# Weights loaded as fp32 and cast on chip, and own places for the second and third block of xT

**Profiler page.** The page is one execution under the profiler, slowest core; times in us unless marked ns, Lnnn a source line. Parts: engine busy times, 40 slices in busy tenths (PEclk is TensorE's granted clock), DMA queues, the critical chain, the costliest instruction groups (busy, mean ns, idle before and its releaser), DMA issues.

```text
span 1918.0 us, 39301 instructions; the slowest of 8 cores (1872.5 to 1918.0 us)
## 1 busy us (share of the span) xinstructions
PE 1598.8 (83%) x16832; PEld 909.5 (47%) x16832; DVE 1113.7 (58%) x2259; ACT 963.8 (50%) x1395; POOL 517.7 (27%) x897
## 2 busy tenths in 40 slices
PE   4797699999997989789997989789997989766634
PEld 1454366556553645445553645446553645344200
DVE  1453344577654565687654556687555555775645
ACT  0243366557674825256674835346685846145500
POOL 1042213121303053530303035440302124720037
PEclk8899799985999999975999999985999999956855
DMA  9399975243738599843647499953556578867787
GB/s 167 65 146 134 170 108 121 41 143 134 215 133 246 164 264 303 259 155 134 173 168 200 175 240 320 262 178 135 139 187 202 208 246 290 283 222 257 294 275 308
DMA packets 110255, 377.06 MB, mean 197 GB/s; under 512 B 9600, under 2 KB 30208, under 8 KB 105344
## 3 DMA queue, kind: packets, MB, share of 16 engines
q1 hardware_dynamic: 69952, 270.73, 43.5%
q0 software_dynamic: 40128, 103.82, 23.5%
HBM read 281.19 MB, written 148.90 MB: 224 GB/s over the span
## 4 chain that ended last, share of the span: by engine, by line
PE 60%; DMA 21%; DVE 8%; POOL 3%; ACT 3%; issue 3%; another core or an unknown queue 1%; SPq 1%; POOLq 0%; DVEq 0%; ACTq 0%
PE X L444 11%; PE S L416 9%; PE X L519 9%; PE X L343 9%; PE X L640 7%; DMA rp_scratch<-rpn 6%; PE S L669 4%; DMA xTb<-xT 3%; DMA rpe<-rp_scratch 3%; PE X L751 3%; DMA xw<-x 2%; DMA w_q<-wq 2%; DVE pTn L463 2%; PE X L366 2%; DMA rpl<-rp_scratch 1%
## 5 line engine op out<-in xcount | busy, mean ns | idle before, releaser
L423 ACT ACTIVATE pr<-S 128x1024 bf16<-128x1024 f32 (+2 forms) x640 | 564.0, 901 | 419.9 <-PE S L416 414.6
L444 PE MATMUL X<-vS,pr 128*128 128x129 bf16 x4352 | 364.6, 221 | 23.4 <-DVE pTn L463 22.9
L444 PEld LDWEIGHTS X<-vS,pr 128*128 128x128 bf16 x4352 | 287.1, 98 | 144.7 <-DVE pTn L463 52.9
L416 PE MATMUL S<-qT,kT 128*128 128x512 bf16 (+3 forms) x1280 | 345.2, 352 | 3.4 <-ACT pr L423 1.6
L519 PE MATMUL X<-w_o,atT 128*128 128x512 bf16 x992 | 238.7, 388 | 22.8 <-DVE xw L526 15.2
L330 ACT CAST rpn<-X 128x512 bf16<-128x512 f32 x280 | 162.0, 589 | 154.7 <-PE X L751 114.3
L343 PE MATMUL X<-xTb,w_q 128*128 128x512 bf16 x992 | 236.0, 384 | 4.3 <-ACT atT L330 2.6
L659 ACT CAST gq<-X 128x512 bf16<-128x512 f32 x256 | 148.3, 586 | 121.6 <-PE X L640 101.7
L659 DVE CAST gq<-X 128x512 bf16<-128x512 f32 x256 | 172.9, 689 | 58.1 <-PE X L640 37.5
L640 PE MATMUL X<-pmt,x2b 32*128 32x128 bf16 x2048 | 157.7, 300 | 20.1 <-DVE gq L659 6.7
L350 DVE SCALAR_TENSOR_TENSOR qT<-X,bq_s,pe_s 128x512 bf16<-128x512 f32 x124 | 92.9, 749 | 137.1 <-PE X L343 136.9
(11 more groups left out here) (108 smaller groups left out, 1864.9 us busy)
## 6 DMA issues: line engine op xcount, KB each, us to landing
rp_scratch<-rpn SPq DMA_DIRECT2D x64, 1024.0 KB, 6.3
rpe<-rp_scratch SPq DMA_DIRECT2D x56, 1024.0 KB, 14.1
xw<-x SPq DMA_DIRECT2D x64, 512.0 KB, 5.6
w1s<-cw SPq DMA_DIRECT2D x32, 1024.0 KB, 5.9
x_scratch<-xw POOLq DMA_DIRECT2D x60, 512.0 KB, 7.4
x2f<-x_scratch SPq DMA_DIRECT2D x52, 512.0 KB, 7.9
y<-x2f POOLq DMA_DIRECT2D x52, 512.0 KB, 8.7
w2s<-cw SPq DMA_DIRECT2D x48, 512.0 KB, 4.5
```

The source lines that it names most:

```text
L416: t = P.pe(lambda e, kc=kc, q0=q0, col=col, w=w, slot=slot: e.matmul(S[sl][:, col: col + w], kT[slot][:, (kc % 4) * 128: (kc % 4) * 128 + ...
L423: ex = P.act(lambda e: e.activation(out=pr[pl][:, 0: width], in_=S[sl][:, 0: width], func=AF.Exp, bias=-CSHIFT, scale=SCALE), [pr_free[pl] ...
L444: t = P.pe(lambda e, kc=kc, q0=q0, col=col, sub=sub, c0=c0, slot=slot: e.matmul(PV[sub // 2][:, c0: c0 + 129], pr[pl][:, col + sub * 128 - ...
```

**Timings so far.**

| what | before |
|---|---|
| time, median of 3 runs | 1914.29 us (1913.11 to 1946.68) |
| the profiled execution's own time | 1919.52 us |
| its span, slowest core (core 3) | 1918.0 us |
| spans of the 8 cores | 1872.5 to 1918.0 us |
| busy: TensorE, VectorE, ScalarE, GpSimd | 83%, 58%, 50%, 27% |
| DMA by GpSimd's queue (software) | 103.82 MB, 23.5% of 16 engines' span |
| DMA by the hardware queue | 270.73 MB, 43.5% of 16 engines' span |
| `x2b<-xw` on GpSimd, 128x1024 fp32 to bf16 | 1201 ns each |
| DMA busy share, 150 to 200 us and 200 to 250 us (core 3) | 0.98 and 0.99 |

**Reference program.**

```python
q = x @ Wq + bq + pe;  k, v = split(x @ Wkv + bkv);  k = k + pe      # x: 32 sequences x 2048 x 1024
attn = softmax(causal(q @ k.T / sqrt(128))) @ v
x = layernorm(x + attn @ Wo)
logits = grouped(x) @ Wc + bc + tie          # groups of 32 tokens, 128 experts
perm = (logits == max over the 32 tokens)
inner = relu(permuted @ W1 + b1)             # 128 experts, 1024 -> 32
x = layernorm(x + scatter(inner @ W2 + b2))  # 32 -> 1024
```

**Change tried.**

- The first xT, w_kv, w_q, w_o, w_c and b2 are loaded as fp32 into places that nothing uses yet, by SyncE's queue (w_kv by ScalarE's), and cast to bf16 by ScalarE, VectorE or GpSimd, whichever the model at build time has free first. w_o is loaded once w_q has been cast out of the same place. The small constants are issued after the first loads.
- The second and third block of xT have places of their own, and the second of `pe` as well, so these loads wait for no matmul. They and all later blocks of xT still use the casting DMA of GpSimd's queue.
- The expert weights go in 32 pieces of 128x2048: fp32 into one of four places, a cast by GpSimd, a bf16 store to `cw1` or `cw2`. Load and store are in SyncE's queue. A piece may be taken up from 0.4 of block 0 on (before: 0.8), once w_o, w_c and b2 are cast and its place is free.

```diff
@@ -231,6 +231,18 @@
     x2f = [at(f"x2f{i}", [128, 1024], F32, U + (40, 44, 32, 36)[i] * KB) for i in range(4)]
 
 
+    pe_1 = at("pe_1", [128, 512], F32, PM)
+    st_x = at("st_x", [128, 4096], F32, XB)
+    st_q = at("st_q", [128, 8192], F32, U)
+    st_kv = at("st_kv", [128, 2048], F32, U + 32 * KB)
+    st_c = at("st_c", [128, 1024], F32, U + 40 * KB)
+    st_b = at("st_b", [128, 1024], F32, U + 44 * KB)
+    st_o = at("st_o", [128, 8192], F32, U)
+    st_w = [at(f"st_w{i}", [128, 2048], F32, U + i * 8 * KB) for i in range(4)]
+    st_n = [at(f"st_n{i}", [128, 2048], BF16, U + 32 * KB + i * 4 * KB) for i in range(4)]
+    xTa = [xTb, at("xT1", [128, CH * 512], BF16, XB + 16 * KB), at("xT2", [128, CH * 512], BF16, XB + 24 * KB)]
+
+
...
@@ -252,11 +264,8 @@
     const_tok = {}
 
     def load(dst, src, key, eng="sync"):
-        const_tok[key] = P.dma(eng, dst, src, "c_" + key)
-
-    for dst, src, key in [(bq, dbq, "bq"), (bk, dbk, "bk"), (bvb, dbvb, "bvb"), (bc, dbc, "bc"), (b1, db1, "b1"),
-                          (tie, dtie, "tie"), (ident, dident, "ident"), (tri, dtri, "tri")]:
-        load(dst, src, key)
+        const_tok[key] = P.dma(eng, dst, src, "c_" + key, size=32768)
+
     P.pool(lambda e: e.memset(mhalf, -0.5))
     mhalf_tok = (OWN["gpsimd"], 1)
     ones_tok = None
...
@@ -285,30 +294,102 @@
 
     def load_pe(n):
         qb = n % NQB
-        pe_tok[n] = P.dma("sync", pe_s, dpe[:, qb * 512: qb * 512 + 512], "d_pe", [pe_free.get(n - 1)], size=262144)
+        pe_tok[n] = P.dma("sync", pe_of(n), dpe[:, qb * 512: qb * 512 + 512], "d_pe1" if n == 1 else "d_pe",
+                          [pe_free[0 if n == 2 else n - 1]] if n > 1 else (), size=262144)
+
+    def pe_of(n):
+        return pe_1 if n == 1 else pe_s
+
+    def xbuf(n):
+        return xTa[n] if n < 3 else xTb
 
     def load_xT(n):
         s, qb = divmod(n, NQB)
         src = dxT[s].rearrange("(c p) t -> p c t", p=128)[:, :, qb * 512: qb * 512 + 512]
-        xT_tok[n] = P.dma("gpsimd", xTb.rearrange("p (c t) -> p c t", c=CH), src, "d_xT", [qkv_done.get(n - 1)],
-                          size=2097152)
-
-    load_pe(0)
-    load_xT(0)
-    load(w_kv, dwkv, "wkv", "gpsimd")
+        xT_tok[n] = [P.dma("gpsimd", xbuf(n).rearrange("p (c t) -> p c t", c=CH), src,
+                           f"d_xT{n}" if n < 3 else "d_xT", [qkv_done[0 if n == 3 else n - 1]] if n > 2 else (),
+                           size=2097152)]
+
+    def cast_any(dst, src, after, cols):
+
+        t0 = P.at(after)
+        done = [(max(P.clock[e], t0) + 0.15 + cols * c, e)
+                for e, c in (("scalar", 0.0008), ("vector", 0.00105), ("gpsimd", 0.00117))]
+        cost, e = min(done)
+        cost -= max(P.clock[e], t0)
+        if e == "scalar":
+            return P.act(lambda e: e.copy(dst, src), after, cost=cost)
+        return (P.dve if e == "vector" else P.pool)(lambda e: e.tensor_copy(dst, src), after, cost=cost)
+
+
+    staged = {}
+    x0 = dxT[0].rearrange("(c p) t -> p c t", p=128)
+    for i in range(2):
+        staged[f"x{i}"] = P.dma("sync", st_x[:, i * 2048: i * 2048 + 2048].rearrange("p (c t) -> p c t", c=4),
+                                x0[:, 4 * i: 4 * i + 4, 0: 512], f"c_x{i}", size=1048576)
+        if i == 0:
+            staged["kv"] = P.dma("scalar", st_kv, dwkv, "c_kv", size=1048576)
     for i in range(4):
-        load(view(w_q, i * 256, (1024, CH), (1, 256)),
-             bass.AP(dwq.tensor, dwq.offset + i * 256, [[CH * 1024, 128], [1024, CH], [1, 256]]), f"wq{i}", "gpsimd")
-    load(w_o, dwo, "wo", "gpsimd")
-    load(w_c, dwc, "wc", "gpsimd")
-    load(b2, db2, "b2", "gpsimd")
-    cast1, cast2 = [None] * 8, [None] * 16
-
-    def cast_piece(i, after):
-        if i < 8:
-            cast1[i] = P.dma("gpsimd", cw1[i], dw1[i], "d_cw1", [after])
-        else:
-            cast2[i - 8] = P.dma("gpsimd", cw2[i - 8], dw2[i - 8], "d_cw2", [after])
+        staged[f"q{i}"] = P.dma("sync", st_q[:, i * 2048: i * 2048 + 2048].rearrange("p (c t) -> p c t", c=8),
+                                bass.AP(dwq.tensor, dwq.offset + i * 256, [[CH * 1024, 128], [1024, CH], [1, 256]]),
+                                f"c_q{i}", size=1048576)
+        if i == 0:
+            load_pe(0)
+            load_pe(1)
+            for dst, src, key in [(bq, dbq, "bq"), (bk, dbk, "bk"), (bvb, dbvb, "bvb"), (bc, dbc, "bc"), (b1, db1, "b1"),
+                                  (tie, dtie, "tie"), (ident, dident, "ident"), (tri, dtri, "tri")]:
+                load(dst, src, key)
+    load_xT(1)
+    xT_tok[0] = [cast_any(xTb[:, i * 2048: i * 2048 + 2048], st_x[:, i * 2048: i * 2048 + 2048],
+                          [staged[f"x{i}"]], 2048) for i in range(2)]
+    const_tok["wkv"] = cast_any(w_kv, st_kv, [staged["kv"]], 2048)
+    for i in range(4):
+        const_tok[f"wq{i}"] = cast_any(view(w_q, i * 256, (1024, CH), (1, 256)), view(st_q, i * 2048, (256, CH), (1, 256)),
+                                       [staged[f"q{i}"]], 2048)
+    load_xT(2)
+    staged["c"] = P.dma("sync", st_c, dwc, "c_c")
+    staged["b"] = P.dma("sync", st_b, db2, "c_b")
+
+    def load_wo():
+        for i in range(4):
+            sl = slice(i * 2048, i * 2048 + 2048)
+            staged[f"o{i}"] = P.dma("sync", st_o[:, sl], dwo[:, sl], f"c_o{i}", [const_tok[f"wq{i}"]], size=1048576)
+            when_reached([staged[f"o{i}"]], lambda i=i, sl=sl: wo_tok.append(
+                cast_any(w_o[:, sl], st_o[:, sl], [staged[f"o{i}"]], 2048)))
+
+        def small():
+            const_tok["wc"] = cast_any(w_c, st_c, [staged["c"]], 1024)
+            const_tok["b2"] = cast_any(b2, st_b, [staged["b"]], 1024)
+        when_reached(list(staged.values()), small)
+
+    wo_tok = []
+
+
+    cast1, cast2 = [None] * 16, [None] * 16
+    stage_free, narrow_free, stage_open = [None] * 4, [None] * 4, [True] * 4
+
+    def cast_piece(i):
+        k = i % 4
+        stage_open[k] = False
+        src = dw1[i // 2][:, i % 2 * 2048: i % 2 * 2048 + 2048] if i < 16 else dw2[i - 16]
+        dst = cw1[i // 2][:, i % 2 * 2048: i % 2 * 2048 + 2048] if i < 16 else cw2[i - 16]
+        first = wo_tok + [const_tok["wkv"], const_tok["wc"], const_tok["b2"]]
+        got = P.dma("sync", st_w[k], src, f"d_cl{k}", [stage_free[k]] + (first if i < 4 else []), size=1048576)
+
+        def cast():
+            t = P.pool(lambda e: e.tensor_copy(st_n[k], st_w[k]),
+                       [got, narrow_free[k]] + (first if i < 4 else []), cost=2.4)
+            stage_free[k] = t
+
+            def store():
+                narrow_free[k] = P.dma("sync", dst, st_n[k], f"d_cs{k}", [t])
+                if i < 16:
+                    cast1[i] = narrow_free[k]
+                else:
+                    cast2[i - 16] = narrow_free[k]
+                stage_open[k] = True
+            when_reached([t], store)
+        when_reached([got], cast)
 
 
     ring = {"ids": list(range(8))}
...
     def unit_k(n):
         b, ps = mbank()
         for c in range(CH):
             t = P.pe(lambda e, c=c: e.matmul(
-                ps, w_kv[:, c * 256: c * 256 + 128], xTb[:, c * 512: c * 512 + 512],
+                ps, w_kv[:, c * 256: c * 256 + 128], xbuf(n)[:, c * 512: c * 512 + 512],
                 start=(c == 0), stop=(c == CH - 1)),
-                [xT_tok[n], const_tok["wkv"], free[b]] if c == 0 else (), done=(c == CH - 1), cols=512)
...
+    cast_over = []
     w2_tok, w2_free = {}, [None, None]
     rpn_free, rpe_free = [None, None], [None] * 10
     x2f_free = [None] * 4
@@ -619,7 +703,7 @@
 
     def load_w1(c):
         w1_tok[c] = P.dma("sync", w1s[c % 2], cw1[c], f"d_w1{c % 2}",
-                          [cast1[7], rpe_free[2 + c % 2], w1_free[c % 2]], size=1048576)
+                          (cast_over if c < 2 else []) + [cast1[2 * c], cast1[2 * c + 1], rpe_free[2 + c % 2], w1_free[c % 2]], size=1048576)
 
...
-                [(lambda: (n - 1, 7) in at_tok, lambda t4=t4: [at_tok[(n - 1, 7)], xw_tok[(n - 1, t4)]],
+                [(lambda: (n - 1, 7) in at_tok and len(wo_tok) == 4, lambda t4=t4: [at_tok[(n - 1, 7)], xw_tok[(n - 1, t4)]],
                   lambda t4=t4, hf=hf: unit_wo(n - 1, t4, hf)) for t4 in range(4) for hf in range(2)],
...
             if pos["block"] > opened:
                 opened = pos["block"]
                 add_block(opened)
-            while casts and casts[0][0] <= pos["done"]:
-                cast_piece(casts.pop(0)[1], pv_tok["t"])
+            while (casts and casts[0][0] <= pos["done"] and stage_open[casts[0][1] % 4] and len(wo_tok) == 4
+                   and "b2" in const_tok):
+                cast_piece(casts.pop(0)[1])
             moves = []
             if iq < len(steps) and iq <= ip + 2:
                 st = steps[iq]
...
-    casts = [(0.8 + 2.7 * i / 24, i) for i in range(24)]
+    casts = [(0.4 + 3.2 * i / 32, i) for i in range(32)]
     for t4 in range(4):
         load_x(0, t4)
     unit_k(0)
     unit_v(0)
     for h in range(8):
```

(34 more changed lines are left out.)

**Effect.** New time over old: 0.9834, so faster.

The changed kernel took 1881.07 us (median of 4 runs, 1878.41 to 1882.72), the kernel before 1913.7 us on the same chips (median of 4, 1910.42 to 1946.68). The ratio is 0.9834, 95% interval 0.9812 to 0.9856: 1.7% faster, and within 3 us of the 1884 us that were forecast. Medians of some experiments contain disturbed launches, which the ratios leave out, so experiments are told by their ratio to the kernel before.

What follows compares the result with a forecast made beforehand. TensorE was taken to set the pace nearly everywhere, but to be fed by DMA up to about 230 us. 12 + 3 + 18 - 3 = 30 us off gave 1884 us, range 1864 to 1908.

Steps and rivals of the forecast that it cites:

- nothing is given back later: After the early stages nothing much of the 30 us gain is lost again, as later stages are bound by matmuls.
- The expert weights, forecast 18 us: Stage moving expert weights: 1 MB hardware transfers let xw loads follow in a few us, removing 18 of 27.6 us of waits.
- The 15 us wait for xT, forecast 12 us: After block 0's Q: loading xT of blocks 1 and 2 early removes about 12 of the 15 us wait.
- the start, forecast 3 us: Kernel start: still fed by the same 7 MB of fp32, plus second xT and a cast, so only 3 us off.
- GpSimd's casts, forecast a cost of 3 us: Expert-weight stage: 32 casts of about 2.4 us on GpSimd, 77 us, cost perhaps 3 us through delayed layer norms.
- The rival (1930 us): Late weight pieces hold up xw loads and layer norms, 1 to 2 us each over 32; no separate chance given.

**Why the prediction was right in its sum and off in its terms.**

The forecast was 30 us off (1884 us), and 32.6 us came off (1913.7 to 1881.07 us, ratio 0.9834). The main cause: TensorE lost time to DMA in the first 400 us, and the change took two such losses away, of nearly the same size. The staged start by itself took 0.9906 of before, the new expert pieces by themselves 0.9921; their product, 0.983, is what was measured (0.982 with both and one place for xT, 0.9834 with all). On the mean of the 8 cores the first gather matmul, which ends the first four blocks of attention, comes at 384.5 us instead of 413.2. From there to the end the kernels take 1478.0 and 1482.8 us, a difference within what executions of one kernel show. So "nothing is given back later" was right.

That the sum came out so near was luck. The forecast had 15 us for the start and 15 for the stage from the first output projection to the first gather (18 from the expert weights, less 3 for GpSimd's casts). Measured were 5.0 and 23.7 us: the two errors, 10 us too much and 8.7 too little, cancel.

**The expert weights, forecast 18 us.** The step was that an xw load can follow a hardware transfer quickly, where it had waited 44 us behind casting transfers. The size was nearly right, the reason was wrong: neither the hardware queue nor the larger transfers gave it. The old schedule had one transfer every 0.1125 of a block, the first eight of them twice as large as the rest, so half of the 32 MB was issued from 91 to 140 us. With everything else of the changed kernel in place, the old 24 casting transfers took 297.2 us from the first output projection to the first gather. The same transfers in the same queue, spread evenly by their bytes from 0.4 of block 0 on, took 277.7 us, 19.5 less. TensorE, VectorE, ScalarE and SyncE worked in the same order in both. In the stretch of 150 to 200 us TensorE went from 31.70 to 47.79 us of busy time (core 1), and the kernel as a whole from 0.9893 to 0.9820 of before. The rest of the way from 311.5 us, the stage of before, to 297.2 came with the other parts: 10.3 us with the staged start, 4.0 with the early xT. Taken in the other order, the new pieces alone bring the stage to 289.9 us, and start and xT leave it at 287.8: the parts draw on the same waits.

What held TensorE was a round trip: a finished xw tile is stored, and only then can the next one be loaded into its place. The chain before has both, on the slowest core (start, us, what):

```profile
122.76 25.11 DMA x_scratch<-xw
147.88 44.23 DMA xw<-x
```

With the old transfers put back into the changed kernel the store landed after 16.0 us, with the even ones after 6.4, and the load after 25.9 and 14.5 us (medians of core 1 from 110 to 200 us). The residual add and the output projection stood behind them, 17.5 us in one wait on the slowest core. In the kernel before TensorE waited 14 to 22 us for the residual add into xw on each of the 8 cores, in the changed one on none. The Trainium skill, "DMA: Bandwidth & Descriptors", section "Issuing engines are not separate DMA queues", says that DMAs of all issuing engines end up on the same 16 DMA engines and interleave there. The traces agree: the load of xw, in SyncE's queue, slowed down with what GpSimd's queue held.

The waits also cost clock. With the bunched transfers the granted clock of core 1 was 1.00 up to 180 us. TensorE then stood idle for 17.9 us, up to 198.9, and the clock was 0.75 from 180 to 190 us and 0.50 from 190 to 200; with the even transfers it was 1.00 over the whole stretch of 150 to 200 us. The traces have matmuls of 512 columns at 634 ns in the lower of the two levels (1.2 GHz, as at the start of the kernel) and at 379 ns in the higher (2.4 GHz).

**The 15 us wait for xT, forecast 12 us; and the start, forecast 3 us.** Together 15, measured 5.0 at the first output projection. Both steps failed, in opposite ways. Loading the first weights in fp32 and casting them on chip is worth 10.0 us by itself (first output projection at 91.7 us instead of 101.7, first Q matmul at 22.6 instead of 34.1). I had counted the same 7 MB at the same rate, and the traces don't contradict the rate: on core 1 the last piece of w_q lands at 41.2 us instead of 51.2. What I hadn't counted are the four xw tiles, 2 MB, which SyncE issues from 8 to 11 us in the kernel before, so that they share the DMA engines with w_q, and from 31 us on with the staged start, behind w_q. As an estimate from these sizes and times, 9 MB in 51.2 us and 7 MB in 41.2 are nearly the same rate. No run moved the xw loads alone, so this cause is argued and not shown.

The early transfers of xT do end the 15 us wait, but they hold up w_q. With them the first Q matmul comes at 35.8 us, without them at 22.1; the last Q matmul of block 0 starts at 58.0 us against 43.5, and the first output projection at 96.7 against 90.8. Part of it is the issue itself: SyncE's queue took 13.83 us to issue `pe` instead of 7.99, and issued the last three pieces of w_q 12.8 us later. A wait was moved from block 1 to block 0, with 5.9 us on top. A wait seen in the chain isn't a gain as long as the bytes that end it have to share the DMA engines with bytes that are needed sooner. In the time of the slowest core the difference isn't resolved (0.9834 with, 0.9820 without); in the mean of the 8 spans it is 5.7 us.

**GpSimd's casts, forecast a cost of 3 us through delayed layer norms, measured 9.6 us.** The room on GpSimd was there; a cast took 1.89 us, not 2.4. But the stage took 287.8 us with the route through SBUF, and 278.2 us with the 32 pieces as paced casting transfers. The mean of the 8 spans is 9.8 us apart as well; the time of the slowest core doesn't resolve it (0.9834 and 0.9816 of before). So casting the expert weights on GpSimd, which the change is named after, costs time, and the gain of that part comes from how evenly it spreads the bytes. TensorE's waits account for 7.2 of the 9.6 us, in means of the 8 cores: 3.2 us for a late xT, 2.3 for `pr`, 1.7 for VectorE's copy of `x2T`, the transposed tile of the gating, and none of these three waits is there with the paced casting transfers. It isn't plainly a fuller pipe: the DMA engines were busy for 0.78 to 0.85 of the stage with the casts and 0.79 to 0.82 without. The 16 MB of added stores that I had counted are added to what passes the DMA engines (377 MB before, 417 after), while what is read from and written to DRAM is the same in both profiles, 281.19 and 148.90 MB. From 250 to 300 us three cores with a DMA share of 1.01 still had TensorE busy for 47 us, where the slowest, at the same share, had 39.81.

The wait for `pr` is a wait for VectorE. From the trace after, core 1, VectorE and then GpSimd (start, us, what):

```profile
264.24 0.76 DVE L514 TENSOR_TENSOR pr<-pr,tri_s 128x256 bf16<-128x256 bf16 x1
270.10 0.75 DVE L453 SCALAR_TENSOR_TENSOR kT<-X,bk_s,pe_s 128x512 bf16<-128x512 f32 x1 [5.10 <-PE X L449]
270.79 7.70 DVE L514 TENSOR_TENSOR pr<-pr,tri_s 128x256 bf16<-128x256 bf16 x1
```

```profile
270.94 7.40 POOL L380 CAST st_n<-st_w 128x2048 bf16<-128x2048 f32 x4
```

A multiplication that takes 0.29 us in the median took 7.70 us and ended 0.15 us after four casts in a row on GpSimd, and TensorE waited 6.6 us for it. In the five kernels without these casts the longest such multiplication of that stage was 1.17 us, over all 8 cores of each. In the three kernels with them the longest was 1.7 to 7.7 us on each of the 8 cores. The Trainium skill, "SBUF — State Buffer", section "Who interferes with whom", says that a VectorE instruction with two inputs in SBUF contends with a GpSimd instruction that reads SBUF, and that issue order decides who blocks. The trace agrees on which instruction suffers. On the order it doesn't plainly agree: VectorE's instruction starts 0.15 us before the first cast by its record, and still stood behind four casts, not behind one.

**The rival (1930 us), in which late pieces in SyncE's and GpSimd's in-order queues hold up layer norms,** didn't come about. GpSimd did wait for pieces, 38.0 and 19.5 us in total on core 1, but 7.9 us at the longest, and TensorE had no wait for xw behind it.

Open: whether the 10.3 us that the stage lost with the staged start alone (311.5 to 301.2 us) are all thinner traffic. TensorE's waits for xw and xT account for 8.1 of them, and two of the eight large casting transfers were issued some 25 us sooner, but no run tested that. Open too: what an earlier first place and an even spacing give each by itself, and what the early xT would give with even expert transfers and a start that issues w_q first, which wasn't tried.

**What to carry to other kernels.**

Spread background transfers by their bytes, not by their count: a schedule of equal steps with large pieces first filled the DMA engines here and turned a store-then-load round trip of the main path into a stall, though the load was in another queue than the large pieces. Before a load is moved earlier, ask what it will share the DMA engines with; a prefetch beside the first weights delayed the first matmuls by 13.7 us. A cast on GpSimd is not free for VectorE when VectorE reads two SBUF operands: one such instruction stood behind a whole row of casts. Whether casts kept apart would cost less wasn't tried.

**What the runs showed that I had not expected.**

- Issuing on SyncE's queue took long when much had been issued before: the issue of `pe`, the fourth there, took 13.83 us in the changed kernel and 7.99 us without the early xT, against 0.76 us in the kernel before, and the small constants behind it took 1.0 to 4.4 us each. So small constants between the first and the second piece of w_q put off the second piece. Nothing in the traces says what the queue waits for.
- One VectorE tensor_tensor with two SBUF inputs was held for 7.70 us, through four GpSimd casts in a row (1.89 us each).
- The gain of three parts is not the sum of the gains of each: at the first gather the start alone gave 20.3 us, the pieces alone 17.2, both 34.8, and with the early xT 28.7.
